# Second-half projections in an earlier order; v bias by TensorE with ScalarE eviction; two sums of squares on GpSimd

**Profile.** How to read it: one execution, slowest core, us unless ns; L and a number is a source line. 1 busy time by engine, 2 the same in 40 slices (tenths; PEclk the granted TensorE clock), 3 DMA queues, 4 the chain that set the end, 5 groups by cost and what they waited for, 6 DMA issues and landing times.

```text
span 149.7 us, 3326 instructions
## 1 busy us (share of the span) xinstructions
PE 139.4 (93%) x1311; PEld 108.9 (73%) x1317; DVE 104.1 (70%) x216; ACT 80.3 (54%) x162; POOL 58.8 (39%) x77
## 2 busy tenths in 40 slices
PE   7999999999999979799687999998999999999992
PEld 6669989998778868678576788885475866644481
DVE  0199835637677899599989999757989999430131
ACT  3202333358877968868796874843598734410000
POOL 7800000079300053132552708992667993330000
DMA  5799999559200000000000000000000000011112
GB/s 178 231 420 418 403 410 416 213 159 426 122 0 4 0 7 0 4 0 4 0 4 0 2 0 4 0 0 2 0 4 0 0 0 0 7 70 70 70 70 70
DMA packets 3903, 14.18 MB, mean 95 GB/s; under 512 B 560, under 2 KB 816, under 8 KB 3504
## 3 DMA queue, kind: packets, MB, share of 16 engines
q1 hardware_dynamic: 3888, 13.98, 24.2%
HBM read 12.67 MB, written 1.31 MB: 93 GB/s over the span
## 4 chain that ended last, share of the span: by engine, by line
PE 68%; DVE 20%; ACT 4%; POOL 3%; issue 2%; DVEq 0%; POOLq 0%
PE bank L953 46%; PE o_ps L953 17%; DVE ssum L766 4%; DVE e L759 3%; DVE mx L756 3%; PE bank L1081 2%; PE bank L1097 2%; DVE squ L912 1%; ACT qt L521 1%; DVE ms L776 1%; POOL a L401 1%; DVE kt L737 1%; DVE v L740 1%; POOL e L398 1%; PE o_ps L973 1%
## 5 line engine op out<-in xcount | busy, mean ns | idle before, releaser
L453 POOL TENSOR_TENSOR gl<-squ,gh 128x384 f16<-128x384 f32 (+1 forms) x20 | 18.8, 955 | 11.7 <-ACT gh L589 11.7
L953 PE MATMUL bank<-zth,qfc 128*128 128x256 f16 (+2 forms) x84 | 22.2, 293 | 1.1 <-DVE ztl L809 1.0
L953 PE MATMUL bank<-ztl,qfc 128*128 128x256 f16 (+2 forms) x84 | 22.3, 293 | 0.0
L953 PE MATMUL o_ps<-qproj,gh 128*128 128x512 f16 (+1 forms) x60 | 19.6, 344 | 0.0
L953 PE MATMUL o_ps<-qproj,gl 128*128 128x512 f16 (+1 forms) x60 | 19.5, 343 | 0.0
L953 PE MATMUL bank<-wc,wqkv_s 128*128 128x129 f32 x160 | 19.3, 274 | 0.0
L953 PEld LDWEIGHTS bank<-wc,wqkv_s 128*128 128x128 f32 x160 | 18.7, 191 | 0.6 <-issue 0.5
L398 POOL TENSOR_TENSOR e<-e,ratio 128x480 f32<-128x480 f32 (+2 forms) x7 | 5.6, 799 | 31.4 <-DVE ratio L770 31.4
L643 ACT ACTIVATE rel<-bank 128x384 f32<-128x384 f32 (+1 forms) x20 | 8.7, 435 | 10.5 <-PE bank L953 10.5
L953 PE MATMUL bank<-kt,qt 64*60 64x60 f32 (+1 forms) x352 | 11.7, 217 | 1.9 <-ACT qt L521 0.9
L500 ACT ACTIVATE mt<-bank 128x258 f32<-128x258 f32 x10 | 3.9, 387 | 17.6 <-PE bank L953 17.6
(11 more groups left out here) (150 smaller groups left out, 330.5 us busy)
## 6 DMA issues: line engine op xcount, KB each, us to landing
wqkv_s<-wqkv SPq DMA_DIRECT2D x10, 512.0 KB, 9.3
fc_raw<-w_fc SPq DMA_DIRECT2D x4, 640.0 KB, 8.0
proj_raw<-w_proj SPq DMA_DIRECT2D x2, 1280.0 KB, 7.6
wo_s<-wo SPq DMA_DIRECT2D x1, 1024.0 KB, 15.4
out<-orow SPq DMA_DIRECT2D x4, 256.0 KB, 2.0
pt_wcol<-xw SPq DMA_DIRECT2D x1, 576.0 KB, 3.7
wpos<-w_pos SPq DMA_DIRECT2D x1, 258.0 KB, 2.7
b_b<-b SPq DMA_DIRECT2D x1, 256.0 KB, 5.8
```

Source lines behind the costliest of these rows:

```text
L453: pool.tensor_tensor(gl[:, c, t0 * P:t1 * P], squ[k % 3][:, 0:(t1 - t0) * P], gh[:, c, t0 * P:t1 * P], ALU.subtract).then_inc(gl_rdy, 1)
L953: return pe.matmul(o, l, r, start=start, stop=stop, skip_group_check=True)
```

**Starting point.**

| | before |
|---|---|
| time, median of 3 | 151.9 us |
| the profiled execution: time, span | 151.53 us, 149.7 us |
| PE busy (matmul) | 139.4 us (93%) |
| DVE busy | 104.1 us (70%) |
| ACT busy | 80.3 us (54%) |
| POOL busy | 58.8 us (39%) |
| chain of waits: PE, DVE, ACT, POOL | 68%, 20%, 4%, 3% of the span |

**Task.**

```python
q = einsum('bsd,od->bso', x, wq); k = einsum(..., wk); v = einsum(..., wv)   # x: normed tokens
scores = einsum('bhqd,bhkd->bhqk', q, k) / sqrt(dh)
attn = softmax(scores + causal)
attn = attn[:, :nh] - attn[:, nh:] * lmbda
out = einsum('bhqk,bhkd->bhqd', attn, v)
o = out.reshape(b, nh, s, nh, dv // nh)                                      # groups of 8
o = o * rsqrt(mean(o * o, -1) + EPS) * (1 - L_INIT)
...
h = square(relu(x @ ternarize(w_fc).T)) @ ternarize(w_proj).T
```

**Patch.** Five things are changed. `fill` hands out three projections a group for groups 0 to 4 and one for group 5 (19, 22, 25, 28, 31, 34, 35, 36, 37, 38), where it was 19, 21, 24, 27, 29, 32, 35, 36, 37, 38. The v tiles 3, 4 and 5 are evicted by ACT (a copy) and no longer by DVE with an addition. Their bias is added in PSUM by two more matmuls with one row of ones, for the high and the low part of the bias row. POOL makes those two parts once, ahead of the loop. The sums of squares of tiles 0 and 1 are made on POOL, in three additions each, after combine(1) and combine(2); DVE keeps those of tiles 2 to 5.

```diff
-        fill = [n_first + (n_second - n_first) * i // HALF_G[0] for i in range(HALF_G[0] + 1)]
+        fill = [min(n_first + 3 * i, n_second) for i in range(HALF_G[0] + 1)]
...
-        def is_q(u):
-            return uses[u][0] == "qk" and uses[u][2] < NPAIR
+        def by_act(u):
+            kind, half, c = uses[u]
+            return c < NPAIR if kind == "qk" else half >= 3
...
+            pool.wait_ge(cv_rdy, 1)
+            pool.wait_ge(bias_rdy, 1)
+            pool.wait_ge(kv_ev, n_first - sum(by_act(u) for u in range(n_first)))
+            pool.tensor_copy(cvh[0:1, :], cv_b[0:1, :]).then_inc(cvh_rdy, 1)
+            pool.wait_ge(cvh_rdy, 1)
+            pool.tensor_tensor(cvl[0:1, :], cv_b[0:1, :], cvh[0:1, :].bitcast(F32), ALU.subtract).then_inc(cvl_rdy, 1)
+            def sum_squares(T):
+                w = osq[T % 2][:, :, :, :].rearrange("p g j (c d) -> p (g j c) d", d=RMSW)
+                pool.wait_ge(on_rdy, T + 1)
+                link(pool.tensor_tensor(w[:, :, 0:4], w[:, :, 0:4], w[:, :, 4:8], ALU.add))
+                link(pool.tensor_tensor(w[:, :, 0:2], w[:, :, 0:2], w[:, :, 2:4], ALU.add))
+                pool.tensor_tensor(ms[:, 2 * T:2 * T + 2].rearrange("p g j c -> p (g j c)").unsqueeze(2),
+                                   w[:, :, 0:1], w[:, :, 1:2], ALU.add).then_inc(msp_rdy, 1)
             for b in range(len(SUM_PARTS)):
                 combine(b)
+                if b in (1, 2):
+                    sum_squares(b - 1)
...
+            def evacuate_v(u):
+                act.wait_ge(ring_mm, u + 1)
+                act.activation(v[:, uses[u][1], :], ring[u % 3], ACT.Copy).then_inc(q_ev, 1)
...
-                if T >= 2:
-                    act.wait_ge(ms_rdy, T - 1)
+                if 2 <= T < 4:
+                    act.wait_ge(msp_rdy, T - 1)
+                elif T >= 4:
+                    act.wait_ge(ms_rdy, T - 3)
...
-                dve.wait_ge(ms_rdy, ROOTS[b][1])
+                dve.wait_ge(msp_rdy, 2)
+                dve.wait_ge(ms_rdy, ROOTS[b][1] - 2)
...
-                if g >= 6 and g % 2 == 0:
-                    sum_squares((g - 6) // 2)
+                if g == 10:
+                    sum_squares(2)
...
-                        last = mm(o, xl, mh[:, 4 * D:], False, True)
+                        last = mm(o, xl, mh[:, 4 * D:], False, T < 3)
+                        if T >= 3:
+                            pe.wait_ge(cvl_rdy, 1)
+                            mm(o, ones[0:1, :].bitcast(F32R), cvh[0:1, :], False, False)
+                            last = mm(o, ones[0:1, :].bitcast(F32R), cvl[0:1, :], False, True)
```

More of the change, by code:

```diff
@@ L188, in audio_block @@
         qproj = at("qproj", [P, HC, D], F16, rm)
+        cvh = at("cvh", [P, D], F32R, rm + 6144)
+        cvl = at("cvl", [P, D], F32R, rm + 8192)
         qfc = at("qfc", [P, KD, HID], F16, region(2 * KD * HID))
@@ L244, in audio_block @@
         dv_rdy, cv_mm, cv_rdy = sem("dv_rdy"), sem("cv_mm"), sem("cv_rdy")
+        cvh_rdy, cvl_rdy = sem("cvh_rdy"), sem("cvl_rdy")
         ring_mm, pads_rdy = sem("ring_mm"), sem("pads_rdy")
@@ L249, in audio_block @@
         at_mm, at_rdy, av_mm, on_rdy = sem("at_mm"), sem("at_rdy"), sem("av_mm"), sem("on_rdy")
+        msp_rdy = sem("msp_rdy")
         ms_rdy, msq_rdy, root_rdy, rms_rdy, on2_rdy = (sem("ms_rdy"), sem("msq_rdy"), sem("root_rdy"), sem("rms_rdy"),
@@ L274, in audio_block @@
         n_second = n_uses - (NT - 3)
-        fill = [n_first + (n_second - n_first) * i // HALF_G[0] for i in range(HALF_G[0] + 1)]
+        fill = [min(n_first + 3 * i, n_second) for i in range(HALF_G[0] + 1)]
         fill += range(n_second + 1, n_uses + 1)
         fill += [n_uses] * (NG + 1 - len(fill))
-        def is_q(u):
-            return uses[u][0] == "qk" and uses[u][2] < NPAIR
+        def by_act(u):
+            kind, half, c = uses[u]
+            return c < NPAIR if kind == "qk" else half >= 3
         def evacuated(u):
-            n = sum(is_q(w) for w in range(u + 1))
-            return (q_ev, n) if is_q(u) else (kv_ev, u + 1 - n)
+            n = sum(by_act(w) for w in range(u + 1))
+            return (q_ev, n) if by_act(u) else (kv_ev, u + 1 - n)
         def groups(half):
@@ L515, in evacuate @@
                 for u in range(u0, u1):
-                    if is_q(u):
-                        _, half, c = uses[u]
+                    if by_act(u):
+                        kind, half, c = uses[u]
+                        if kind == "v":
+                            evacuate_v(u)
+                            continue
                         g0, g1 = groups(half)
@@ L1035, in scores @@
                     u = (2 * NPAIR if g == 0 else n_second) - 1
-                    nq = sum(is_q(w) for w in range(u + 1))
+                    nq = sum(by_act(w) for w in range(u + 1))
                     pe.wait_ge(q_ev, nq)
```

**After the run.** Run time stayed within half a per cent, up by 0.35%.

The changed kernel takes 152.5 us (median of 12 runs, 152.19 to 152.87), the kernel before 151.86 us beside it (12 runs): ratio 1.0035, 95% interval 1.0019 to 1.0052. By the ratio that is 0.53 us slower (0.64 us between the medians), small but clear of noise, where 0.7 us faster was forecast.

What follows compares the result with a forecast made beforehand. DVE was taken to bound the loop from group 6, PE close behind. PE's extra 1.4 us met 1.4 us of slack, leaving the projections' gain: 151.9 - 0.7 = 151.2 us, 8 in 10 between 150.3 and 152.0.

Steps and rivals of the forecast that it cites:

- reading of the bounds: Group 6 to loop end: DVE binds, busy 15.88 of 16.80 us, PE follows with 14.11 and binds once DVE is relieved.
- the price of the v bias on PE: Scores of group 6 to group 10: six more matmuls of 512 columns at 0.23 us pitch add 1.4 us on PE.
- this way to the other side: PE drains at the one-row matmuls' shape change, adding another 1.4 us: 152.6 us; slower by over 0.5% got 0.10.
- The earlier projections: Before group 6's scores: only one k tile is left to evict, so these scores start about 0.7 us sooner.
- The slack: Groups 9 and 10: DVE lagged PE's scores by about 1.4 us, set against PE's extra 1.4 us.
- The eviction by ACT: Attention loop: three v evictions, 0.69 us each on DVE, move to ACT, which has room for them.
- sums on GpSimd: Attention loop: two sums of squares, 0.68 us each on DVE, move to POOL, which has room for them.

**Why the prediction was wrong.**

The change was forecast to gain 0.7 us (151.9 to 151.2) and lost 0.53 us. Its reading of the bounds was right: DVE bound the loop from group 6 on with PE close behind, and with DVE relieved PE binds. The step that failed is the price of the v bias on PE: the sum put the change of the matmuls' shape at nothing.

**The main cause: three v tiles lengthened PE's path by 2.26 us, not by 1.4.** The prediction priced the six one-row matmuls at the pitch of their neighbours, 6 x 0.23 = 1.4 us. From the scores of group 6 to those of group 9 PE took 69.39 - 61.38 = 8.01 us before and 71.79 - 61.52 = 10.27 us after, 0.75 us for each tile. With the same six matmuls made over 128 rows, zeros below the bias, it took 71.34 - 61.94 = 9.40 us. So six more matmuls cost 1.39 us, as priced, and their one-row shape a further 0.87 us. In the changed kernel's timeline the steps into, between and out of two one-row matmuls take 0.33, 0.34 and 0.32 us, and the four transposes behind them 0.50 us to the next matmul in place of 0.44 (64.59 - 64.09 and 63.65 - 63.21). Over 128 rows the three steps are 0.23 to 0.24 us.

The times agree. With the six matmuls taken out and nothing else, the kernel took 151.34 us in place of 152.5, 0.38% below the kernel before; with the six over 128 rows it took 151.51 us, 0.29% below. These two are not clear of each other, so how the loss splits is read from the traces: the matmuls cost 1.23 us (36.65 - 35.42 us from the scores of group 0 to the transposes behind the loop), of which 0.69 goes with their shape (13.42 - 12.73 us from the scores of group 6 to those of group 10). That is less than 0.87, because over 128 rows PE gets to group 9 sooner and waits 0.20 us there for ACT.

The price could have been read before the change. Rows of PE and then of its weight loads in the kernel before, where the shape changes for other reasons:

```profile
62.40 0.51 PE L953 MATMUL bank<-mh,ph 128*128 128x512 f32 x1
...
65.55 0.40 PE L953 MATMUL bank<-mh,pl 128*128 128x512 f32 x1
65.88 0.69 PE L953 MATMUL o_ps<-v,ats 60*64 60x64 f32 x32
...
65.88 0.56 PEld L953 LDWEIGHTS o_ps<-v,ats 60*64 60x64 f32 x32 [0.37 <-issue]
```

Into a matmul of 60 rows the step is 65.88 - 65.55 = 0.33 us, with the loads idle for the same 0.37 us. The first 128-row product behind the 64-row scores stands 62.75 - 62.40 = 0.35 us ahead of the next. So the 0.34 us between the two one-row matmuls is not a cost of having one row: in these rows the first matmul behind a change of shape is followed by such a step.

The Trainium skill, TensorEngine Tiling (Array Packing), Key Properties, states that changing the tiling mode drains TensorE. The trace fits it at the steps into and out of the one-row matmuls, 0.33 and 0.32 us in place of 0.23, with the weight loads idle for 0.37 us ahead of both; that a one-row matmul is another tiling mode is not shown by any run here.

The prediction did name this way to the other side, one-row matmuls at twice their pitch, with 152.6 us. The mechanism is the one that the runs bear out; that its number lies so close to the measured 152.5 us is in part luck. It put the shape at 1.4 us where 0.87 was measured, and the two terms that follow were off in the other direction.

**The earlier projections gave 0.48 us, not 0.7.** From the scores of group 0 to those of group 6 it was 18.22 us before and 17.74 after, and with the new list alone 17.75; that kernel took 151.28 us (0.44% faster). The mechanism was right. The missing part is about as long as the mask matmul of group 6, which also stands behind the wait for the last k tile: it starts at 61.21 us, right after that eviction (60.61 + 0.50), and the scores 0.31 us later. That the forecast had left it out is likely but not shown.

**The slack, by which DVE lagged PE's scores and which PE's extra time had to use up, was 1.13 us, not 1.4.** From the start of the scores of group 10 to their maximum on DVE it was 74.69 - 72.70 = 1.99 us before and is 75.80 - 74.94 = 0.86 now, when DVE waits for PE. The whole sum is then -0.48 (projections) + 2.10 (scores of group 6 to those of group 10; the last step, from group 9 to 10, became 0.16 shorter) - 1.13 = +0.49 us, and the time rose by 0.53. Against the forecast of -0.7 us that is a miss of 1.2 us: 0.87 for the shape, 0.22 for the projections and 0.27 for the slack, less the 0.16.

**The eviction by ACT was taken as free and is not.** With the matmuls out, PE still waited 1.05 us for ACT to take the last v tile, behind the exponentials of group 8. With the v tiles back on DVE, and only the earlier projections and the two sums of squares on GpSimd kept, the kernel took 151.01 us (0.78% faster than before). In the traces the sum from the scores of group 0 to the transposes behind the loop splits so: earlier projections -0.47 us, sums on GpSimd a further -0.84 (of the 1.36 us that they took off DVE), ACT as evictor +0.59 (a step that also adds the making of the bias parts on GpSimd, done by 46.5 us of the span), and the bias matmuls +1.23. Two parts of the change gain 1.31 us; the third costs 1.82. The order in which they are added up matters: without the matmuls ACT's wait is seen, with them it is nearly covered (PE's matmuls there go on 0.1 us late).

That the sums on GpSimd need 1.45 us each instead of 0.68 did not cost time, as predicted: the kernel with them and v on DVE is the fastest one measured.

**What to carry to other kernels.**

Before work is moved off the binding engine, ask how much slack the next one has in that very stretch, and price what it gets by steps from start to start that include the change of shape, not by the pitch of its neighbours; such steps often stand in the trace already, wherever that engine changes shape today. A small addition to an accumulation is cheaper when it has the shape of the matmuls around it, even if most of its rows are zeros. A change that bundles three moves should be timed in parts: here two parts gained 0.78% together, and the third lost more than that.

**What the runs showed of the hardware that had not been expected.**

A one-row matmul of 512 columns lasts as long in the records as one of 128 rows, 392 to 495 ns, but starts 0.32 to 0.34 us from its neighbours in place of 0.23; over 128 rows it has the pitch of the rest. The same steps, 0.33 to 0.35 us, stand in the kernel before where 128-row matmuls meet those of 60 or 64 rows, so they go with the change of shape. Its weight load takes 0.18 us against 0.19 for 128 rows. The Trainium skill, TensorE: Matmul & The Clock Gate, LDWEIGHTS (loading the stationary operand), states that a weight load's time goes by columns and not by rows; the trace agrees. What differs at a change of shape is when the load starts: with its own matmul (63.43 us for both), and not with the one before.

On GpSimd, the difference of the bias row and its high part, 512 elements in one partition, took 1.28 us, and the rounding copy of the same row 0.60 us; neither was on the path.
